# A decoder layer on one core: the feed-forward stage with its clip on ScalarE, its norm statistics aggregated on VectorE, and its tiles written out

### What is the reference?

```python
def act_quant(x):                      # per token
    scale = 128 / clip(max(abs(x), axis=-1), EPS)
    return clip(round(x * scale), -128, 127) / scale

def weight_quant(w):                   # ternary, mean-abs scale
    scale = 1.0 / clip(mean(abs(w)), EPS)
    return clip(round(w * scale), -1, 1) / scale

gate = act_quant(x) @ weight_quant(w_gate).T
up = act_quant(x) @ weight_quant(w_up).T
y = fwht(silu(gate) * up)              # Walsh-Hadamard over the 2048 hidden features
out = act_quant(y) @ weight_quant(w_down).T
x = layernorm(x + out)
```

### What was edited?

The second half of the quantization of y moves from VectorE to ScalarE: a relu of (MAGIC + 127) - y_rounded gives 127 minus the clipped value in bf16, and the copy out of PSUM behind the transposes turns it back as 127 - value. The norm's mean and variance come from one `bn_aggr` on VectorE, and GpSimd keeps two small operations in place of ten. The loops are gone from all engines; their bodies are written out for the 16 tiles. The diff, cut to its core (the removed tests on whether the tile's number is constant are left out):

```diff
         scale_ready = sem("scale_ready")
         y_rounded_ready = sem("y_rounded_ready")
-        yq_ready = sem("yq_ready")
+        y_under_ready = sem("y_under_ready")
         stats_ready = sem("stats_ready")
+        moments_ready = sem("moments_ready")
-        SMALL = 10
+        SMALL = 2
...
-        def turns(engine, turn):
-
-            turn(0)
-            with engine.Fori(1, TILES // 2 - LAST_TURNS) as i:
-                turn(i)
-            for i in range(TILES // 2 - LAST_TURNS, TILES // 2):
-                turn(i)
...
             def rstds(j, p):
 
-                pool.wait_ge(stats_ready, j + 1)
+                pool.wait_ge(moments_ready, j + 1)
                 c = slice(p, p + 1)
...
-                small(dif[:, c], s[:, 1:2], s[:, 4:5], ALU.subtract)
-                small(dif[:, c], dif[:, c], half[:], ALU.mult)
-                small(sq[:, c], dif[:, c], dif[:, c], ALU.mult)
-                small(mean[:, c], s[:, 1:2], s[:, 4:5], ALU.add)
-                small(mean[:, c], mean[:, c], half[:], ALU.mult)
-                small(var[:, c], s[:, 2:3], s[:, 5:6], ALU.add)
-                small(var[:, c], var[:, c], one_dth[:], ALU.mult)
-                small(var[:, c], var[:, c], sq[:, c], ALU.add)
-                small(var[:, c], var[:, c], eps[:], ALU.add)
-                small(rstd[:, c], var[:, c], minus_half[:], ALU.pow)
+                nc.gpsimd.tensor_tensor(var[:, c], moments[:, p, 1:2], eps[:], ALU.add).then_inc(rstd_step, 1)
+                pool.wait_ge(rstd_step, SMALL * j + 1)
+                nc.gpsimd.tensor_tensor(rstd[:, c], var[:, c], minus_half[:], ALU.pow).then_inc(rstd_step, 1)
...
+            def clip_y(j, n):
+
+                part = slice(n * I // 2, (n + 1) * I // 2)
+                act.wait_ge(y_rounded_ready, 2 * j + n + 1)
+                if n == 0 and (j):
+                    act.wait_ge(job_done, job_at(j - 1, "y", 1) + 1)
+                nc.scalar.activation(y_under[:, part], y_rounded[:, part], ACT.Relu, bias=top[:, 0:1],
+                                     scale=-1.0).then_inc(y_under_ready, 1)
+
             def take_y(j):
...
-                    nc.scalar.copy(yqT[:, n * I // 2:(n + 1) * I // 2],
-                                   bank("y", n)[:].bitcast(BF16)).then_inc(job_taken, 1)
+                    nc.scalar.activation(yqT[:, n * I // 2:(n + 1) * I // 2], bank("y", n)[:].bitcast(BF16), ACT.Copy,
+                                         bias=127.0, scale=-1.0).then_inc(job_taken, 1)
...
+            def turn(j):
+                p = j % 2
+                take_mixed(j)
+                if j + 3 < TILES:
+                    take_x(j + 3, 1 - p, job_at(j, "x"))
+                if j + 2 < TILES:
+                    silus(j + 2, p, range(2))
+                round_y(j, p)
+                for n in range(2):
+                    if j + 2 < TILES:
+                        silus(j + 2, p, range(2 + n, 3 + n))
+                    clip_y(j, n)
+                take_y(j)
...
             def down(j):
                 for n in range(2):
-                    pe.wait_ge(yq_ready, 2 * j + n + 1)
+                    pe.wait_ge(y_under_ready, 2 * j + n + 1)
...
-            def quantize_y(j):
-                if not isinstance(j, int) or j:
-                    dve.wait_ge(job_done, job_at(j - 1, "y", 1) + 1)
-                for n in range(2):
-                    part = slice(n * I // 2, (n + 1) * I // 2)
-                    dve.wait_ge(y_rounded_ready, 2 * j + n + 1)
-                    nc.vector.tensor_scalar(yq[:, part], y_rounded[:, part], MAGIC, 127.0, ALU.subtract,
-                                            ALU.min).then_inc(yq_ready, 1)
...
                 nc.vector.bn_stats(stats[:, p, :], z[:, p, :]).then_inc(stats_ready, 1)
+                dve.wait_ge(stats_ready, j + 1)
+                nc.vector.bn_aggr(moments[:, p, :], stats[:, p, :]).then_inc(moments_ready, 1)
...
-            nc.vector.memset(half[:], 0.5).then_inc(small_set, 1)
-            nc.vector.memset(one_dth[:], 1.0 / D).then_inc(small_set, 1)
+            nc.vector.memset(top[:], MAGIC + 127.0).then_inc(small_set, 1)
```

More of the change, by code:

```diff
@@ L1008, in feed_forward @@
         minus_half = sb("minus_half", [P, 1])
-        half = sb("half", [P, 1])
-        one_dth = sb("one_dth", [P, 1])
         up_scale = sb("up_scale", [P, 1])
@@ L1033, in feed_forward @@
         y_rounded = sb("y_rounded", [P, I])
-        yq = sb("yq", [P, I], BF16)
+        top = sb("top", [P, 1])
+        y_under = sb("y_under", [P, I], BF16)
         yqT = sb("yqT", [P, I], BF16)
@@ L1038, in feed_forward @@
         stats = sb("stats", [P, 2, 6])
-        mean = sb("mean", [P, 2])
-        dif = sb("dif", [P, 2])
-        sq = sb("sq", [P, 2])
+        moments = sb("moments", [P, 2, 2])
         var = sb("var", [P, 2])
@@ L1070, in feed_forward @@
         step = sem("step")
-        SMALL = 10
+        SMALL = 2
         block = ctx.enter_context(nc.Block())
-        LAST_TURNS = 2
-        def turns(engine, turn):
-            turn(0)
-            with engine.Fori(1, TILES // 2 - LAST_TURNS) as i:
-                turn(i)
-            for i in range(TILES // 2 - LAST_TURNS, TILES // 2):
-                turn(i)
         FILL = 3
@@ L1088, in without_x @@
         def without_x(j):
-            return max(0, j - (TILES - 3)) if isinstance(j, int) else 0
+            return max(0, j - (TILES - 3))
         def place(j, kind, n):
-            has_x = not isinstance(j, int) or j + 3 < TILES
+            has_x = j + 3 < TILES
             return {"mixed": n, "x": 4, "y": 4 + has_x + n, "down": 6 + has_x}[kind]
@@ L1114, in _ @@
                              w_quantized[:, :, m, :].rearrange("c p n -> p c n")).then_inc(w_in[m], 16)
-            with sp.Fori(0, NT) as t:
+            for t in range(NT):
                 for b in range(B):
@@ L1118, in _ @@
                     sp.wait_ge(res_ready, B * t + b + 1)
-                    sp.dma_start(out[b].rearrange("(t p) d -> t p d", p=P)[bass.ds(t, 1)].rearrange("o p d -> p (o d)"),
+                    sp.dma_start(out[b].rearrange("(t p) d -> t p d", p=P)[t],
                                  res[:, p, :]).then_inc(stored[p], 16)
@@ L1128, in stages @@
                 pool.wait_ge(mix_v, 4 * j + 4)
-                if not isinstance(j, int) or j:
+                if j:
                     pool.wait_ge(mix_p, 4 * j)
-                if not isinstance(j, int) or j >= 2:
+                if j >= 2:
                     pool.wait_ge(job_done, job_at(j - 2, "mixed", 3) + 1)
@@ L1142, in rstds @@
             def rstds(j, p):
-                pool.wait_ge(stats_ready, j + 1)
+                pool.wait_ge(moments_ready, j + 1)
                 c = slice(p, p + 1)
[L1146 to L1153, removed]
-                    pool.wait_ge(res_ready, j - 1)
-                s = stats[:, p, :]
-                def small(out, a, b, op):
-                    link(nc.gpsimd.tensor_tensor(out, a, b, op))
-                small(dif[:, c], s[:, 1:2], s[:, 4:5], ALU.subtract)
-                small(dif[:, c], dif[:, c], half[:], ALU.mult)
-                small(sq[:, c], dif[:, c], dif[:, c], ALU.mult)
-                small(mean[:, c], s[:, 1:2], s[:, 4:5], ALU.add)
-                small(mean[:, c], mean[:, c], half[:], ALU.mult)
-                small(var[:, c], s[:, 2:3], s[:, 5:6], ALU.add)
-                small(var[:, c], var[:, c], one_dth[:], ALU.mult)
-                small(var[:, c], var[:, c], sq[:, c], ALU.add)
-                small(var[:, c], var[:, c], eps[:], ALU.add)
-                small(rstd[:, c], var[:, c], minus_half[:], ALU.pow)
[L1171 to L1178, removed]
+                if j >= 2:
+                    pool.wait_ge(res_ready, j - 1)
+                nc.gpsimd.tensor_tensor(var[:, c], moments[:, p, 1:2], eps[:], ALU.add).then_inc(rstd_step, 1)
[3 more added lines that the diff above has]
+                p = j % 2
+                if j + 1 < TILES:
+                    stages(j + 1, 1 - p)
+                rstds(j, p)
+            pool.wait_ge(small_set, 4)
             stages(0, 0)
-            turns(pool, turn)
+            for j in range(TILES):
+                turn(j)
         @block.scalar
@@ L1192, in silus @@
                     act.wait_ge(gate_done, CH * j + c + 1)
-                    if c >= 2 or not isinstance(j, int) or j:
+                    if c >= 2 or j:
                         act.wait_ge(h_ready, CH * j + c - 1)
@@ L1200, in take_mixed @@
                     act.wait_ge(job_done, job_at(j, "mixed", n) + 1)
-                    if n == 0 and (not isinstance(j, int) or j):
+                    if n == 0 and (j):
                         act.wait_ge(had_done, 4 * j)
@@ L1206, in round_y @@
                 act.wait_ge(scale_ready, j + 1)
-                if not isinstance(j, int) or j:
-                    act.wait_ge(yq_ready, 2 * j)
+                if j:
+                    act.wait_ge(y_under_ready, 2 * j)
```

(101 more changed lines are left out.)

### What does the profiler show before the change?

The page is one execution under the profiler, slowest core; times in us unless marked ns, Lnnn a source line. Parts: engine busy times, 40 slices in busy tenths (PEclk is TensorE's granted clock), DMA queues, the critical chain, the costliest instruction groups (busy, mean ns, idle before and its releaser), DMA issues. The chain is left out here.

```text
span 1526.6 us, 15916 instructions
## 1 busy us (share of the span) xinstructions
PE 1242.8 (81%) x5410; PEld 618.6 (41%) x5410; DVE 991.7 (65%) x1103; ACT 592.2 (39%) x1018; POOL 740.3 (48%) x495
## 2 busy tenths in 40 slices
PE   6898888558889989898899989976468787878774
PEld 2444333225334534445344444421135453535443
DVE  0856787837476766656676666651377777777764
ACT  0343141312445344554446544642133434333332
POOL 1000111000677566666767765765055757575663
PEclk9998989788999999999999999987788989989897
DMA  8563353241201111011200210000500000000000
GB/s 304 198 221 114 114 180 113 88 98 45 87 21 43 32 55 34 21 43 32 87 21 22 53 30 3 21 1 1 169 1 8 8 14 7 14 7 14 7 15 21
DMA packets 43726, 90.39 MB, mean 59 GB/s; under 512 B 6328, under 2 KB 22588, under 8 KB 43088
## 3 DMA queue, kind: packets, MB, share of 16 engines
q1 hardware_dynamic: 33904, 53.88, 12.1%
q0 software_dynamic: 6048, 32.25, 6.0%
q10 hardware_dynamic: 3712, 3.48, 0.7%
HBM read 59.15 MB, written 12.47 MB: 47 GB/s over the span
## 5 line engine op out<-in xcount | busy, mean ns | idle before, releaser
L928 DVE TENSOR_REDUCE c_mx<-c_ps_mx 128x1 f32<-128x1024 f32 x256 | 306.5, 1215 | 170.3 <-PE c_ps_mx L849 168.6
L754 ACT ACTIVATE c_probs<-c_ps_s 128x512 f32<-128x512 f32 x512 | 294.8, 599 | 287.5 <-PE c_ps_s L860 275.6
L706 POOL TENSOR_TENSOR c_acc<-c_acc,c_probs 128x1024 f32<-128x1024 f32 x160 | 377.6, 2391 | 58.7 <-ACT c_probs L754 58.1
L860 PE MATMUL c_ps_s<-c_q,c_k 128*128 128x512 f32 x512 | 274.3, 559 | 24.8 <-ACT c_probs L754 17.0
L849 PE MATMUL c_ps_mx<-c_k,c_q 101*128 101x512 f32 x512 | 175.8, 426 | 50.4 <-DVE c_mx L928 41.0
L278 PE MATMUL a_ps_qkv<-a_w_qkv,a_xT 128*128 128x512 f32 x384 | 178.4, 626 | 15.7 <-DMA a_xT<-in_xT_t 8.3
L706 POOL TENSOR_TENSOR c_acc<-c_probs 128x1024 f32<-128x1024 f32 x32 | 75.3, 2377 | 216.2 <-PE c_ps_job L827 157.8
L860 PEld LDWEIGHTS c_ps_s<-c_q,c_k 128*128 128x128 f32 x512 | 95.9, 194 | 197.4 <-ACT c_probs L754 132.6
L873 PE MATMUL c_ps_pv<-c_probs,c_v 128*32 128x512 f32 x1024 | 139.5, 618 | 1.8 <-ACT c_probs L754 1.8
L849 PEld LDWEIGHTS c_ps_mx<-c_k,c_q 101*128 101x128 f32 x512 | 101.1, 203 | 91.6 <-DVE c_mx L928 51.4
L1287 PE MATMUL f_ps_u<-f_w_up,f_xqT 128*128 128x512 bf16 x256 | 78.2, 435 | 60.3 <-DVE f_h L1390 56.2
(11 more groups left out here) (163 smaller groups left out, 1860.2 us busy)
## 6 DMA issues: line engine op xcount, KB each, us to landing
a_w_raw<-in_w_ffn POOLq DMA_DIRECT2D x32, 768.0 KB, 6.8
ctxT<-in_ctxT SPq DMA_DIRECT2D x4, 2048.0 KB, 9.2
c_q<-c_q_hi SPq DMA_DIRECT2D x128, 64.0 KB
w_quantized<-a_w_ints POOLq DMA_DIRECT2D x18, 384.0 KB, 2.8
c_k<-c_k_hi SPq DMA_DIRECT2D x32, 128.0 KB
c_q<-c_q_lo SPq DMA_DIRECT2D x64, 64.0 KB
out<-f_res SPq DMA_DIRECT2D x16, 256.0 KB, 2.0
a_w_qkv<-in_w_qkv SPq DMA_DIRECT2D x3, 1024.0 KB, 11.5
```

The lines of the kernel that those rows point to most:

```text
L706: nc.gpsimd.tensor_tensor(to, old, pair_tile(n), ALU.add).then_inc(summed, 1)
L754: nc.scalar.activation(exp_tile(n), ps_s[n % 2][:], ACT.Exp).then_inc(exp_done, 1)
L860: nc.tensor.matmul(ps_s[n % 2][:], k[:, g, kt * P:(kt + 1) * P], q[:, g, j, :], start=True, stop=True).then_inc(s_done, 1)
L928: nc.vector.tensor_reduce(out=mx[:, i % 2, m:m + 1], in_=ps_mx[m % 2][:], axis=AX.X, op=ALU.max).then_inc(mx_taken, 1)
```

### What were the times without the change?

| | before |
|---|---|
| median of the runs | 1539.73 us |
| the profiled execution: its own time | 1528.38 us |
| its span in the trace | 1526.6 us |
| mean granted TensorE clock | 0.909 |
| busy: TensorE / VectorE / ScalarE / GpSimd | 81% / 65% / 39% / 48% |
| the feed-forward's first transfers start at | 1084 us |

### Did it help?

Faster: a run takes 4.4% less time than it did.

| | before | after |
|---|---|---|
| median of six runs | 1535.97 us | 1466.86 us |
| ratio to before | | 0.9558, 95% interval 0.9513 to 0.9603 |
| profiled execution: its own time / its span | 1528.38 / 1526.6 us | 1455.63 / 1453.8 us |
| mean granted TensorE clock | 0.909 | 0.935 |
| first feed-forward transfers on the chain at | 1085.8 us | 1076.7 us |

The ratio is a gain of 68 us, with 61 to 75 in its interval. The feed-forward accounts for 63.7 us in the two profiled executions.

A forecast was written before the change was run, and what follows sets the result against it. No engine is full; a chain of waits through VectorE, ScalarE and TensorE bounds each 25 us tile. 14 tiles give 46 us; with tile 14, the last tile and the end some 49, so 1491 us, between 1474 and 1509.

The forecast's parts named there:

- The stall: Feed-forward tile: clip holds VectorE 1315.6 to 1320.4 us, delaying last up matmuls; first yqT copy starts 3.5 us earlier after.
- 14 tiles at 3.3 us, 46 us: Feed-forward: 3.5 us a tile from the earlier yqT copy, less 0.2 for aggregation, over 14 tiles.
- Up to the first copy: After the third silu at 1317.2 us: first transposes near 1320.2, first yqT copy about 1320.3 instead of 1323.8.
- TensorE's clock: Feed-forward tiles: TensorE might be granted so much less clock that its 21 us of work takes 26 us.
- The loops: All engines: writing out the loops is worth nothing either way.
- The aggregation: VectorE's part of the chain: the aggregation it gains costs 0.2 us a tile.
- The last tile loses, the end gains: Kernel's end: tile 14 gives about 2.5 us, last tile loses 1.4, eight fewer GpSimd operations give 2.
- The danger named: TensorE's 21 us of work in a 21.5 us tile takes 26; kernel near 1555 us; slower by over 1%: 0.04.

### Why the forecast had the mechanism right and the size too small

The main cause of the outcome: the clip of y stood on VectorE ahead of the third quarter of the hidden product, and TensorE stood idle for some 2.8 us in each tile until VectorE came to it. With the changed kernel's clip alone put back on VectorE the time was 1534.3 us against 1534.6 before, no gain at all; with the clip alone moved to ScalarE and the loops kept it was 1467.5 us, a ratio of 0.960 where the full change has 0.956. In the profiled executions the clip alone gave 56.3 of the feed-forward's 63.7 us.

The forecast was 1491 us, between 1474 and 1509; measured were 1466.9. Point by point:

- **The stall.** The forecast said that the clip holds VectorE for 4.8 us, that the last up matmuls wait behind it, and that the first copy of yqT would start 3.5 us earlier in a tile. That is what happens. In one tile of the middle, the copy starts 19.8 us behind the preceding residual before (1304.01 to 1323.82) and 15.9 after (1264.09 to 1279.97), 3.9 us earlier. One more thing shows that place and not load was at stake: with the clip still on VectorE, but the third hidden quarter put between its two halves, the kernel took 1473.3 us (ratio 0.963), with all of VectorE's work kept. Moving the work to ScalarE wasn't needed for most of the gain; a new order was enough.
- **The term that was mis-sized: 14 tiles at 3.3 us, 46 us.** Measured are 4.36 us a tile (the period, from the mixing of tile 1 to that of tile 15 divided by 14, went from 25.05 to 20.69), 61 us. That is 15 us too little. The chain through a tile, in means of tiles 2 to 13 read from the timelines (us), shows where:

| from the start of ... to the start of ... | before | after | clip alone moved, loops kept | loops alone written out | stall alone filled with matmuls |
|---|---|---|---|---|---|
| residual to mixing (VectorE) | 1.40 | 1.61 | 1.40 | 1.40 | 1.40 |
| mixing to ScalarE's rounding | 8.95 | 8.63 | 8.94 | 8.64 | 8.95 |
| rounding to the third silu | 2.19 | 2.19 | 2.19 | 2.19 | 2.19 |
| third silu to the first copy of yqT | 7.34 | 3.44 | 3.44 | 7.16 | 6.23 |
| first copy to the next residual | 5.19 | 4.81 | 4.91 | 5.07 | 4.90 |
| a tile | 25.07 | 20.68 | 20.88 | 24.46 | 23.67 |

- **Up to the first copy.** From the third silu to the first copy the forecast had 7.3 and 3.8 us; it is 7.34 and 3.44, 0.4 us more gained. After the change ScalarE sets this stretch: third silu, clip, fourth silu, clip and copy follow each other, and the two clips and the copy each start 0.1 us before the record of the operation ahead of them ends (only the fourth silu waits, for TensorE's gate matmuls). The forecast's 0.8 us for the first transposes (1319.4 to 1320.2) was too long as well (they take 0.61 at a granted clock of 1.00), but that cost it nothing: they end at 1279.61, ahead of the copy at 1279.97.
- **TensorE's clock.** The forecast treated it as a danger (denser work, less clock); it went the other way, from 0.91 to 1.00 in the middle tiles. With the stall alone filled by eleven useless matmuls, the kernel before was 23 us faster (ratio 0.985), 1.42 us a tile. Of these, 1.1 us lie ahead of the first copy, and the forecast had them without naming them, since it counted on the last up matmuls ending near 1319.4 us, which takes their 1.04 us and not the 1.77 of the low clock. What it left out is the stretch from the first copy on, with the down projection: it put nothing there, and with the clock kept up that stretch falls from 5.19 to 4.90, 0.3 us. The tile that it read had 4.93 there and lasted 24.7 us, 0.3 less than the mean.
- **The loops.** The forecast took them as worth nothing either way. Written out alone, in the kernel before, they gave a ratio of 0.993, 0.53 us a tile. Beside the moved clip they give 0.4 us a tile: 0.3 from the mixing to the rounding and 0.1 behind the first copy, the two stretches where the kernel with its loops kept stays at 8.94 and 4.91 (its own tiles outside the loops already have 8.64 and 4.81). Together 0.4, 0.3 and 0.4 us are the 1.1 by which these twelve tiles gained more than forecast (4.39 against 3.3).
- **The aggregation.** Forecast as 0.2 us a tile on VectorE's part of the chain; it takes 0.18, and the stretch that holds it grew by 0.21. Its effect with the clip on VectorE was larger, since the clips then grew too (5.25 us for two against 4.86).
- **The last tile loses, the end gains.** Forecast as 2.5 us for tile 14, a loss of 1.4 for the last tile and 2 us at the end, together 3.1. From the last tile's mixing to the end of the span it was 46.3 us (1480.3 to 1526.6) and is 43.3 (1410.5 to 1453.8): 3.0 us. The sum fits in part by luck: tile 14 gave 2.9 us, the last tile lost 2.0 (from residual to residual 17.8 us and now 19.8, as both clips queue behind both roundings), and the end gave 2.2.
- **The danger named.** The way to end slower was priced with some 21 us of TensorE work in a tile. The profile before has less: 276.1 us busy in the 350 us of the middle, 19.8 us a tile, part of it at the low clock; after the change it is 17.8 us.
- **The rest of the 24 us between 1491 and 1466.9.** The term above is 15 of them. The forecast started from 1539.7 us, the median of three runs, where six runs give 1536.0: 3.7 us. The last 5 are the difference between the medians' 69.1 us and the 63.7 of the feed-forward in the two profiled executions, and no part of the forecast's working stands behind them. The profiled spans differ by 72.8 us, of which 9.1 lie ahead of the feed-forward. In seven profiled kernels with the same code there, the feed-forward's transfers started at 1071, 1077, 1086, 1086, 1088, 1089 and 1091 us. So that start is spread whatever the change, and the change's own part in the two profiled executions is 63.7 us, inside the 61 to 75 us of the ratio's interval.

### What carries over to other kernels?

When an engine's program order puts a long operation ahead of a short one that another engine waits for, price the order first: slipping the short operation between the two halves of the long work gave 57 us here, and moving that work to another engine about the same, 61. Where TensorE stands idle in every period, look at the granted clock in the microseconds behind the idle time before reading durations from there: the stall costs its length and then the slow work behind it, 1.4 us a tile here. And take the period, and each stretch of it, as a mean over many tiles, not from one: here the tile read was 0.3 us shorter than the mean.

### What did the runs show of the hardware?

- Work added to TensorE made the kernel faster: eleven 128x512 matmuls a tile, 2.54 us, in a stall of 2.8 us. The four up matmuls behind it went from 1.77 to 1.04 us and the period of a tile from 25.05 to 23.63.
- VectorE's clip depends on what GpSimd does. The timeline of the kernel before, with GpSimd idle in the last tile:

```profile
1511.54 0.69 DVE L1425 TENSOR_SCALAR f_yq<-f_y_rounded 128x1024 bf16<-128x1024 f32 x1 [1.34 <-ACT f_y_rounded L1211]
```

  It takes 0.69 us there and 2.51 us in the mean of the middle tiles, beside GpSimd's wide operations. GpSimd's own two operations on f_mixed took 2.67 and 2.79 us in the median beside the clips, and 2.35 and 2.36 in the changed kernel. In one middle tile the second clip ran from 1317.61 to 1320.44, and ended 0.56 us behind the end of GpSimd's operation at 1319.88. This agrees with the Trainium skill, page "SBUF — State Buffer", section "Who interferes with whom": a VectorE instruction in a two-port mode and a GpSimd instruction exclude each other for their whole length. ScalarE's clip over the same 1024 elements took 1.15 us beside GpSimd's work.
- A relu among ScalarE's silu, identity and copy came at no extra cost on the timeline: the clip starts at 1277.10 us, where the third silu ends, with no idle time between.
